# GpSimd makes the scales of the last stage, ScalarE takes two of its four quantisings

## What was changed

The images' and texts' `TOP`, `SCALE` and `SMALL` columns are made by GpSimd (the small term by a power of -2 instead of a reciprocal and a product). ScalarE quantises the image tile on the way in and the text tile on the way out. VectorE's list is put in another order. Semaphores become counted ones.

```diff
+            def scale_in(i):
+                root("root_in", i + 1, S(i, RMS_IN), S(i, ARG_IN))
+                pool.wait_ge(sem("root_in"), i + 1)
+                pool.wait_ge(sem("max_in"), i + 1)
+                link(P.tensor_scalar(S(i, TOP_IN), S(i, MAX_IN), S(i, RMS_IN), TOP, ALU.mult, ALU.max))
+                P.tensor_scalar(S(i, SCALE_IN), S(i, TOP_IN), wmean[:, 0:1], 1.0 / (TOP * UP), ALU.mult, ALU.mult
+                                ).then_inc(sem("in_scale"), 1)
+            def small(i):
+                pool.wait_ge(sem("in_scale"), i + 1)
+                link(P.tensor_tensor(S(i, SMALL), S(i, SCALE_IN), minus_two[:, :], ALU.pow))
+                P.tensor_scalar(S(i, SMALL), S(i, SMALL), RMS_EPS, None, ALU.mult).then_inc(sem("small"), 1)
+            def scale_out(i):
...
+            scale_in(0)
+            scale_in(1)
+            small(0)
             pool.wait_ge(sem("gains_up"), 2)
             pool.wait_ge(sem("yf_ready0"), 1)
             P.tensor_tensor(yq[:, 0, 0:HALF], yf[:, 0, 0:HALF], g_out_bc[:, 0:HALF], ALU.mult).then_inc(sem("gained"), 1)
+            small(1)
+            scale_out(0)
+            scale_out(1)
...
+            def quant_in(i):
+                act.wait_ge(sem("step_in"), 1)
+                A.activation(xq[:, i, :], xq[:, i, :], ACT.Copy, scale=st[:, i, STEP_IN:STEP_IN + 1], bias=MAGIC
+                             ).then_inc(sem("xq_ready%d" % i), 1)
+            def quant_out(i):
+                act.wait_ge(sem("step_out"), 2)
+                A.activation(yq[:, i, 0:WIDTH[i]], yq[:, i, 0:WIDTH[i]], ACT.Copy, scale=st[:, i, STEP_OUT:STEP_OUT + 1], bias=MAGIC
+                             ).then_inc(sem("yq_ready%d" % i), 1)
...
             residual(0)
+            quant_in(0)
             quant_in_out(0)
             residual(1)
             silu_gate(0)
...
             square(1)
+            quant_out(1)
             quant_out_out(0)
             quant_out_out(1)
...
             over(0, MAX_IN)
+            step_in(0)
             spread(1)
-            step_in(0)
             aggregate(1)
-            quant_in(0)
             arguments_in(1)
             center(1)
-            top_in(0)
             max_in(1)
-            scale_in(0)
             over(1, MAX_IN)
-            over_scale(0)
             step_in(1)
             quant_in(1)
-            small(0)
-            top_in(1)
             gate_up(0, 0)
-            scale_in(1)
             gate_up(0, 1)
-            over_scale(1)
             gain_out(0)
-            small(1)
+            max_out(0)
             gate_up(1)
             gain_out(1)
+            over(0, MAX_OUT)
             arguments_out(0)
             max_out(1)
             join_squares()
-            max_out(0)
             arguments_out(1)
-            over(0, MAX_OUT)
+            step_out(0)
+            quant_out(0)
             join_max()
-            step_out(0)
             over(1, MAX_OUT)
-            quant_out(0)
             step_out(1)
-            quant_out(1)
-            top_out(0)
             quant_out_out()
-            top_out(1)
-            scale_out(0)
-            scale_out(1)
             finish(0)
             finish(1)
```

More of the change, by code:

```diff
@@ L98, in early_fusion @@
         keep = sb("keep", [128, CT * NB, L])
-        minus_half, minus_magic = sb("minus_half", [128, 1]), sb("minus_magic", [128, 1])
+        minus_half, minus_magic, minus_two = (sb(n, [128, 1]) for n in ("minus_half", "minus_magic", "minus_two"))
         Aneg, Ahalf = sb("Aneg", [128, NS, CT]), sb("Ahalf", [128, NS, CT])
@@ L247, in link, with root @@
                 pool.wait_ge(sem("pool_chain"), chain[0])
-            def root(name, dst, src):
-                pool.wait_ge(sem(name + "_in"), 1)
+            def root(name, count, dst, src):
+                pool.wait_ge(sem(name + "_asked"), count)
                 P.tensor_tensor(dst, src, minus_half[0:dst.shape[0], :], ALU.pow).then_inc(sem(name), 1)
@@ L259, in _ @@
             P.memset(minus_magic[:, :], -MAGIC)
+            P.memset(minus_two[:, :], -2.0)
             link(P.memset(keep[:, :, :], 1.0))
@@ L267, in _ @@
             pool.wait_ge(sem("pool_set"), 1)
-            root("root_b1", rstd[0:NX, 1:2], rstd[0:NX, 1:2])
+            root("root_b", 1, rstd[0:NX, 1:2], rstd[0:NX, 1:2])
             pool.wait_ge(sem("ld_const"), 16)
@@ L274, in _ @@
                 P.tensor_scalar(diagD[:, m, :], ident, dpar[:, m:m + 1], 0.25, ALU.mult, ALU.mult).then_inc(sem("diag_ready"), 1)
-            root("root_b0", rstd[:, 0:1], rstd[:, 0:1])
+            root("root_b", 2, rstd[:, 0:1], rstd[:, 0:1])
             pool.wait_ge(sem("wsum_copied"), 1)
@@ L335, in _, with S @@
             times_c(6)
-            for i in range(2):
-                root("root_in%d" % i, st[:, i, RMS_IN:RMS_IN + 1], st[:, i, ARG_IN:ARG_IN + 1])
+            def S(i, k):
+                return st[:, i, k:k + 1]
+            def scale_in(i):
[10 more added lines that the diff above has]
+            def scale_out(i):
+                root("root_out", i + 1, S(i, RMS_OUT), S(i, ARG_OUT))
+                pool.wait_ge(sem("root_out"), i + 1)
+                pool.wait_ge(sem("max_out"), i + 1)
+                link(P.tensor_scalar(S(i, TOP_OUT), S(i, MAX_OUT), S(i, RMS_OUT), TOP, ALU.mult, ALU.max))
+                P.tensor_scalar(S(i, SCALE_OUT), S(i, TOP_OUT), wmean[:, 1:2], 1.0 / (TOP * UP), ALU.mult, ALU.mult
+                                ).then_inc(sem("out_scale"), 1)
+            scale_in(0)
+            scale_in(1)
+            small(0)
             pool.wait_ge(sem("gains_up"), 2)
@@ L341, in _ @@
             P.tensor_tensor(yq[:, 0, 0:HALF], yf[:, 0, 0:HALF], g_out_bc[:, 0:HALF], ALU.mult).then_inc(sem("gained"), 1)
-            for i in range(2):
-                root("root_out%d" % i, st[:, i, RMS_OUT:RMS_OUT + 1], st[:, i, ARG_OUT:ARG_OUT + 1])
+            small(1)
+            scale_out(0)
+            scale_out(1)
         @block.tensor
@@ L775, in quant_in_out @@
                              bias=-MAGIC).then_inc(sem("xqT_ready%d" % i), 1)
+            def quant_in(i):
[6 more added lines that the diff above has]
+                             ).then_inc(sem("yq_ready%d" % i), 1)
             def silu_gate(i):
-                act.wait_ge(sem("in_scale%d" % i), 1)
+                act.wait_ge(sem("in_scale"), i + 1)
                 for part, o_ in enumerate(gate_ps[i]):
@@ L832, in measure @@
                 link(V.bn_aggr(mean_var[r, i, :], stats[r, i, :]))
-                V.tensor_scalar(rstd[r, i:i + 1], mean_var[r, i, 1:2], LN_EPS, None, ALU.add).then_inc(sem("root_b%d_in" % i), 1)
+                V.tensor_scalar(rstd[r, i:i + 1], mean_var[r, i, 1:2], LN_EPS, None, ALU.add).then_inc(sem("root_b_asked"), 1)
             def normalize(i, src):
                 r = slice(0, ROWS[i])
-                dve.wait_ge(sem("root_b%d" % i), 1)
+                dve.wait_ge(sem("root_b"), 2 - i)
                 V.tensor_scalar(xn[r, i, :], src, mean_var[r, i, 0:1], rstd[r, i:i + 1], ALU.subtract, ALU.mult
@@ L1061, in arguments_in @@
                 V.tensor_scalar(S(i, ARG_IN), variance, 1.0 + RMS_EPS, RMS_EPS * LN_EPS, ALU.mult, ALU.add
-                                ).then_inc(sem("root_in%d_in" % i), 1)
+                                ).then_inc(sem("root_in_asked"), 1)
             def center(i):
@@ L1071, in max_in @@
                 dve.wait_ge(sem("centered%d" % i), 1)
-                step(i, V.tensor_reduce(S(i, MAX_IN), xq[:, i, :], AX.X, ALU.max, apply_absolute_value=True))
+                V.tensor_reduce(S(i, MAX_IN), xq[:, i, :], AX.X, ALU.max, apply_absolute_value=True).then_inc(sem("max_in"), 1)
             def over(i, largest):
-                settled(i)
+                dve.wait_ge(sem("max_in" if largest == MAX_IN else "max_out"), i + 1)
                 step(i, V.reciprocal(S(i, ONE_OVER), S(i, largest)))
             def step_in(i):
-                dve.wait_ge(sem("root_in%d" % i), 1)
+                dve.wait_ge(sem("root_in"), i + 1)
                 settled(i)
-                step(i, V.tensor_scalar(S(i, STEP_IN), S(i, ONE_OVER), TOP, S(i, RMS_IN), ALU.mult, ALU.min))
-            def top_in(i):
-                step(i, V.tensor_scalar(S(i, TOP_IN), S(i, MAX_IN), S(i, RMS_IN), TOP, ALU.mult, ALU.max))
+                V.tensor_scalar(S(i, STEP_IN), S(i, ONE_OVER), TOP, S(i, RMS_IN), ALU.mult, ALU.min).then_inc(sem("step_in"), 1)
             def quant_in(i):
-                settled(i)
+                dve.wait_ge(sem("step_in"), i + 1)
                 V.tensor_scalar(xq[:, i, :], xq[:, i, :], S(i, STEP_IN), MAGIC, ALU.mult, ALU.add).then_inc(sem("xq_ready%d" % i), 1)
[L1092 to L1104, removed]
             def gate_up(i, part=0):
@@ L1123, in arguments_out @@
             def arguments_out(i):
-                settled(i)
+                dve.wait_ge(sem("small"), i + 1)
                 if i == 0:
                     dve.wait_ge(sem("squares0"), 1)
```

(20 more changed lines are left out.)

## The program it belongs to

```python
def rmsnorm(x, g):
    return x * rsqrt(mean(x * x, -1) + 1e-6) * g
def activation_quant(x):
    scale = 127.0 / maximum(max(abs(x), -1), 1e-5)
    return clip(round(x * scale), -128, 127) / scale
def weight_quant(w):
    scale = 1.0 / maximum(mean(abs(w)), 1e-5)
    return clip(round(w * scale), -1, 1) / scale
def bitlinear(x, w, g):
    return einsum('bsd,od->bso', activation_quant(rmsnorm(x, g)), weight_quant(w))
...
x = layernorm(h)
up, gate = split(bitlinear(x, w_in, g_in), 2, -1)
h = h + bitlinear(silu(gate) * up, w_out, g_out)
```

## Baseline

| | us |
|---|---|
| median of 3 runs (lowest to highest) | 100.0 (99.26 to 100.04) |
| the profiled execution's own time | 99.14 |
| its span, slowest core (all cores) | 97.1 (93.7 to 97.1) |
| busy PE / DVE / ACT / POOL | 81.8 / 70.0 / 64.0 / 38.9 |

### Profiler output for the unedited kernel

How to read it: one execution, slowest core, us unless ns; L and a number is a source line. 1 busy time by engine, 2 the same in 40 slices (tenths; PEclk the granted TensorE clock), 3 DMA queues, 4 the chain that set the end, 5 groups by cost and what they waited for, 6 DMA issues and landing times.

```text
span 97.1 us, 1514 instructions; the slowest of 8 cores (93.7 to 97.1 us)
## 1 busy us (share of the span) xinstructions
PE 81.8 (84%) x520; PEld 70.8 (73%) x520; DVE 70.0 (72%) x132; ACT 64.0 (66%) x161; POOL 38.9 (40%) x45
## 2 busy tenths in 40 slices
PE   5786989999999996783669999669998979998980
PEld 5676975869999985473469989668986658967840
DVE  0000459663339639999999999999999995899980
ACT  5000121984147869799999999999999997147030
POOL 6000170000402013073799489939499900223400
PEclk9999999995799999999966999999999999999999
DMA  2989999992000000539600000000000000000002
GB/s 51 190 176 267 256 219 203 223 210 89 0 0 0 0 1 6 91 123 406 285 0 0 0 0 0 0 7 0 0 0 0 0 0 0 0 0 7 0 3 61
DMA packets 3139, 6.98 MB, mean 72 GB/s; under 512 B 458, under 2 KB 1724, under 8 KB 3036
## 3 DMA queue, kind: packets, MB, share of 16 engines
q1 hardware_dynamic: 3132, 6.89, 27.9%
HBM read 6.72 MB, written 0.16 MB: 71 GB/s over the span
## 4 chain that ended last, share of the span: by engine, by line
PE 36%; POOL 23%; issue 15%; DMA 11%; DVE 8%; SPq 4%; ACT 1%; POOLq 0%; DVEq 0%; ACTq 0%
PE PS L348 28%; POOL out_ring L303 14%; DMA patch_sb<-in_patches_dram 7%; POOL in_ring L316 5%; PE PS L508 5%; DMA b_rows<-b_by_pair 5%; POOL guard_ring L333 3%; SPq L215 2%; SPq L218 1%; POOL out_ring L301 1%; DVE h L1172 1%; SPq L191 1%; PE PS L413 1%; PE PS L579 1%; DVE raw_or_gate L1110 1%
## 5 line engine op out<-in xcount | busy, mean ns | idle before, releaser
L508 PE MATMUL PS<-out_ring,eighth 128*128 128x192 f32 x96 | 19.9, 358 | 3.6 <-POOL out_ring L303 2.7
L508 PEld LDWEIGHTS PS<-out_ring,eighth 128*128 128x128 f32 x96 | 17.0, 206 | 5.5 <-POOL out_ring L303 3.5
L348 PE MATMUL PS<-ones 128*128 128x128 f32 x116 | 19.2, 317 | 1.0 <-DVE ones L822 1.0
L348 PEld LDWEIGHTS PS<-ones 128*128 128x128 f32 x116 | 17.6, 227 | 1.6 <-DVE ones L822 1.0
L303 POOL TENSOR_TENSOR out_ring<-out_ring,c_rows 128x1152 f32<-128x1152 f32 x6 | 15.8, 2630 | 6.5 <-DVE out_ring L1016 6.5
L743 ACT ACTIVATE guard_ring<-later,Ahalf 128x192 f32<-128x192 f32 x48 | 17.3, 442 | 0.6 <-DVE later L976 0.6
L487 PE MATMUL PS<-ones 128*128 128x128 f32 x80 | 12.0, 285 | 2.5 <-DVE PS L999 1.5
L487 PEld LDWEIGHTS PS<-ones 128*128 128x128 f32 x80 | 10.3, 191 | 4.3 <-DVE PS L999 1.7
L999 DVE TENSOR_TENSOR_SCAN PS<-decay_ring,PS 128x1152 f32<-128x1152 f32 x5 | 12.8, 2562 | 0.5
L732 ACT ACTIVATE decay_ring<-delta_pad,Aneg 128x190 f32<-128x190 f32 x30 | 10.9, 441 | 0.0
L1016 DVE SCALAR_TENSOR_TENSOR out_ring<-guard_ring,PS 128x1152 f32<-128x1152 f32 x7 | 9.5, 1355 | 0.7
(11 more groups left out here) (163 smaller groups left out, 132.8 us busy)
## 6 DMA issues: line engine op xcount, KB each, us to landing
raw_or_gate<-in_f_in_dram SPq DMA_DIRECT2D x1, 768.0 KB, 11.7
c_rows<-c_by_pair SPq DMA_DIRECT2D x1, 768.0 KB, 8.4
patch_sb<-in_patches_dram SPq DMA_DIRECT2D x2, 320.0 KB, 7.1
w_in_sb<-in_w_in_dram SPq DMA_DIRECT2D x1, 576.0 KB, 15.2
w_mix_sb<-in_w_mix_dram SPq DMA_DIRECT2D x1, 432.0 KB
f_out_raw<-in_f_out_dram SPq DMA_DIRECT2D x1, 384.0 KB, 12.7
c_rows<-c_by_pair SPq DMA_DIRECT2D x2, 192.0 KB, 6.0
b_rows<-b_by_pair SPq DMA_DIRECT2D x1, 384.0 KB, 6.6
```

The lines of the kernel that those rows point to most:

```text
L348: return pe.matmul(o_, l_, r_, start=start, stop=stop)
L508: ins = pe.matmul(y_ps[m], eighth[:, :], out_ring[:, p % RING, m, :, s, :], start=False, stop=(p, s) == (PAIRS - 1, 1), skip_group_check=True)
```

## Timing with the edit

Run time went up by 2.7%.

| | before | changed |
|---|---|---|
| median (lowest to highest), us | 100.02 (99.26 to 100.36) | 102.27 (100.98 to 104.23) |
| ratio, 95% interval | | 1.0272 (1.0194 to 1.0350) |
| the profiled execution's own time, us | 99.14 | 102.17 |
| its span, slowest core (all cores), us | 97.1 (93.7 to 97.1) | 100.4 (95.0 to 100.4) |
| busy PE / DVE / ACT / POOL, us | 81.8 / 70.0 / 64.0 / 38.9 | 83.4 / 68.8 / 64.8 / 43.0 |

The change made the kernel slower. The last row is the measure used from here on: the time from the start of the image tile's statistics behind the mixer to the issue of the text tile's store, read from the timeline of each core. On the core of the page before it is 94.74 - 82.84 = 11.90 us, on that of the page after 98.04 - 85.03 = 13.01.

The account below looks back on a forecast made before the run. The tail was taken as bound by a chain of short steps over VectorE, TensorE and ScalarE. Terms: 0.25 + 0.2 - 0.02 = 0.43 us later, so 100.4 us expected, range 99.6 to 101.0.

Parts of the forecast that it names:

- The path through VectorE's maximum: Output side: image maximum before the text gate product delays text maximum, TensorE's queue and image turn, 0.43 us in sum.
- The 0.25: VectorE's text gate product starts at about 89.24 instead of 88.99, as the image maximum waits for GpSimd's product near 88.5.
- These hide: GpSimd: copies at 0.19 to 0.24 us, power 0.55; image scale ready by about 85, small term before the gain product.
- its way to a clear loss: GpSimd's small term and power at twice the price: gain product 0.7 us late, about 101.1 us; over 1% slower 0.18.
- Text quantising ends near 93.05, in time: Output side: ScalarE's text quantising ends near 93.05, in time for its turn after the image turn at about 92.85.
- ScalarE's earlier start: Front: ScalarE, free after its copy at 84.33, quantises the image tile instead of VectorE, about 0.1 us earlier.

## Looking back

### Why the prediction was wrong: two late paths side by side, and three sizes

The main cause: the change made two paths to the last products late by almost the same 1 us, and either of them alone holds the end. On one, VectorE's image maximum, which waits for GpSimd's late gain product, stands ahead of the text tile's work. On the other, GpSimd's image scale stands ahead of the text tile's root, and VectorE's image quantising ahead of the join of the text maximum. The last stretch, from the image tile's statistics to the text tile's store, grew from 11.90 to 13.01 us on every core, 1.11 us of the 2.25 us by which the median time rose. Putting VectorE's image maximum back behind the text tile's products gave 12.80 us; putting GpSimd's two output roots ahead of its output scales gave 12.84; both, with the text maximum's join again ahead of the image quantising, gave 12.11. The join was moved in no run by itself, so its share of the second path is not known: with the maximum alone put back, the reciprocal behind the join ended 9.70 us into the stretch, later than the 9.34 at which the text step started with all three edits.

Times of the changed kernel are set against those before by taking off 2.19 us, for its stretch began at 85.03 us and not at 82.84.

- **The path through VectorE's maximum: right in kind, half in size.** The prediction was that the image maximum, moved ahead of the text tile's gate product, would delay the text maximum, TensorE's queue and the image turn by 0.43 us: 0.25 for the gate product (89.24 instead of 88.99) and 0.2 for a reciprocal and an argument step behind it. The gate product started at 92.11 - 2.19 = 89.92, so 0.93 us late, and the two small steps added only 0.04: the text maximum came 0.97 us later (8.05 us into the stretch against 7.08) and the image turn 0.98 later. The 0.25 let the image maximum start where GpSimd's product ends, near 88.5. But VectorE's own half of that product stands ahead of the maximum in VectorE's list, and in the kernel before it ended only at 88.88:

```profile
87.87 0.73 POOL L341 TENSOR_TENSOR tmp_or_up<-raw_or_gate,rows_bc 128x256 f32<-128x256 f32 x1 [1.90 <-DVE raw_or_gate L1110]
...
88.21 0.67 DVE L1116 TENSOR_TENSOR tmp_or_up<-raw_or_gate,rows_bc 128x256 f32<-128x256 f32 x1
```

  VectorE's new order of the output side, put alone into the kernel before, cost 0.67 us (12.57 against 11.90). GpSimd's lateness is on top: with its product put ahead of the small terms the changed kernel's stretch fell by 0.33, to 12.69.
- **"These hide" failed.** GpSimd's scales and small terms were to lie in its idle time, so that its gain product would still end near 88.5 on the clock of the profile before. The image tile's scale did hide (ready at 87.38 - 2.19 = 85.19, forecast about 85), but the product ended at 91.41 - 2.19 = 89.22 against 88.60 before. The list before it grew: the text tile's scale could start only 0.51 us after the text maximum of the input side (88.47 to 88.98), its two steps took 0.41 and 0.26 us, and then came the image tile's small term, a 0.56 us power and a 0.22 us product (clock of the changed kernel's profile):

```profile
88.12 0.35 DVE L1115 TENSOR_REDUCE st<-xq 128x1 f32<-128x192 f32 x1
...
88.98 0.41 POOL L345 TENSOR_SCALAR st<-st 128x1 f32<-128x1 f32 x1 [0.59 <-DVE st L1115]
...
89.48 0.26 POOL L346 TENSOR_SCALAR st<-st,wmean 128x1 f32<-128x1 f32 x1
...
89.70 0.56 POOL L352 TENSOR_TENSOR st<-st,minus_two 128x1 f32<-128x1 f32 x1
...
90.36 0.22 POOL L353 TENSOR_SCALAR st<-st 128x1 f32<-128x1 f32 x1
```

  One 128x1 step is cheap; four in one list ahead of a product that VectorE waits for are not. The prediction had named this delay, 0.7 us (0.60 measured at the product's start), as its way to a clear loss, but by a doubled price of the small term; the price held, and the order of the list did it: with the small terms behind it the product started 5.12 us into the stretch, against 5.63 in the changed kernel and 5.03 before.
- **"Text quantising ends near 93.05, in time" failed, and this was the missing second path.** On the same clock ScalarE's text quantising ended at 96.03 - 2.19 = 93.84. GpSimd's image scale, from 93.92 to 94.72, stands between the image root and the text root, and ScalarE's list has the text quantising ahead of the image tile's conversion. So the text's lateness became the image's: the conversion began 10.90 us into the stretch instead of 9.88, and with the image turn back at 9.51 it still began at 10.70.
- **ScalarE's earlier start was no gain.** The image quantising was to reach TensorE 0.1 us sooner. VectorE's step did come 0.08 us sooner (86.84 - 2.19 = 84.65 against 84.73), but ScalarE took 0.46 us where VectorE took 0.32, and TensorE's turn began 0.08 us later (87.60 - 2.19 = 85.41 against 85.33). On the text side it is 0.51 against 0.35 us. With both late paths put back the stretch stayed 0.21 us over the kernel before; this is where that lies in the trace, though no run moved the quantisings back alone.
- **The rest of the measured time is not settled.** 1.11 us are 1.1%; the first comparison gave a ratio of 1.027 (1.019 to 1.035), a second one 1.017 (1.007 to 1.026). Whole times resolve little here: with GpSimd's roots put first the stretch was still 0.94 us longer than before, and the ratio was 1.003 (0.997 to 1.008). In the profile of the changed kernel the two slowest cores had TensorE at a granted clock of 0.57 from 12 to 24 us, for most of that time at 0.50, the lower of its two levels, long before the edited part; no core of the profile before was under 0.86 there:

```profile
core 1: us, PE busy (x) PEld busy (x) DVE busy (x) ACT busy (x) POOL busy (x), PEclk, DMA share, GB/s
12.00:24.00 12.00, 11.89 (x80) 8.97 (x80) 6.03 (x12) 4.59 (x11) 1.89 (x5) 0.57 0.76 182
...
core 3: us, PE busy (x) PEld busy (x) DVE busy (x) ACT busy (x) POOL busy (x), PEclk, DMA share, GB/s
12.00:24.00 12.00, 11.40 (x106) 8.78 (x105) 7.89 (x20) 6.59 (x17) 2.31 (x8) 1.00 0.83 186
```

  These are two cores of one execution of the changed kernel, TensorE's clock third from the end; core 1 reached the last stretch at 85.03 us, core 3 at 79.64. In the runs after the first comparison, kernels that share the changed one's early part had a mean clock under 0.925 on 24 of 304 core spans (four of them the cores of one die in one execution, at 0.78 to 0.84), those with the early part of the kernel before on 16 of 288; the first comparison adds 4 of 32 for the changed kernel. Nor does the clock explain all: the slowest core of the profile before had 0.92 from 12 to 24 us and still began the stretch 3.3 us after the first. The quickest core of each profile began it at 78.7 to 79.6 us with either early part, so the early part itself is not longer. The kernel with both paths put back has the same early instructions as the changed one, and ran at 97.74 us beside 99.32. Nothing here shows that the change brings the low clock about, and these counts don't exclude that it shifts it a little.

The range of 99.6 to 101.0 us was too narrow for a second reason: single executions of either kernel scatter by over 3 us, those above 102 us all with a low clock on some core (0.896 to 0.915), and the three executions of before that were at hand did not show it.

### What to carry to other kernels

When a step moves to an idle engine, read what that engine's fixed list now puts ahead of the next operation that others wait for: idle share doesn't help a step that stands in order. Compare all paths into the join before and after, not the one that was critical; two paths of equal lateness hide each other, so undo them together before acquitting either. And where whole times scatter with the clock, measure the stretch behind the last event that the edit leaves alone: here it was the same within 0.03 us on eight cores.

### What the runs showed of the hardware

VectorE and GpSimd can hold each other up when both work in SBUF. VectorE's 128x256 product takes 0.42 to 0.43 us alone, and took 0.67 to 0.76 us when it started 0.25 to 0.34 us after GpSimd's product of the same size; each time it ended 0.28 us after GpSimd's. In the changed kernel it started 0.27 us ahead of GpSimd's and took 0.43. GpSimd's 128x1 scale steps take 0.26 to 0.30 us alone and 0.41 to 0.52 beside VectorE's 0.49 us quantising of 128x512. The Trainium skill, in "SBUF — State Buffer", section "Who interferes with whom", calls the port pair that these two share an exclusive lock, and says that the order of issue decides which of the two waits. The order of the starts, and the ends of these operations soon after the other's end, agree with that; why VectorE's product needed only 0.28 us after GpSimd's end, and not its 0.43, is not shown.

The 128x1 scale step of the text tile started 0.49 to 0.52 us after the maximum that it waits for, where the image tile's started 0.18 to 0.19 us after its own, in all six profiles with these steps on GpSimd. Between the two stand VectorE's reciprocal and step (0.16 and 0.21 us), which GpSimd does not need; its step started within 0.03 us of the end of VectorE's. Why it waits is not shown.
